# A recommendation model's embedding bags on eight cores: which engine rounds which piece of a table, and when

## What was changed

Pieces are numbered 0, 1, 2 in each table. Before, VectorE rounded pieces 1 and 2 and ScalarE piece 0; now VectorE rounds 0 and 2 and ScalarE 1. VectorE takes piece 0 (rounding and subtraction) one round earlier, in the last round of the table's counting in place of the first round of the next table's. ScalarE rounds its piece seven chunks ahead of the chunk at which it is due, in place of four: piece 1 is due at chunk 5 of the next table, so it is rounded ahead of chunk 14, where piece 0 was rounded ahead of chunk 13.

```diff
-ACT_LEAD = 4
+ACT_LEAD = 7
...
-DVE_ROUNDED = (1, 2)
+DVE_ROUNDED = (0, 2)
...
+def split_step(s):
+
+    return piece_due(split_piece(s)) - (ROUND_CHUNKS if s % SPLITS == 0 else 0)
...
-                while pieces < SPLIT_PIECES and piece_due(split_piece(pieces)) < ROUND_CHUNKS * (r + 1):
+                while pieces < SPLIT_PIECES and split_step(pieces) < ROUND_CHUNKS * (r + 1):
                     take_rest(pieces)
                     pieces += 1
```

## What the kernel has to compute

```python
dense_x = mlp(dense_features, d_w1, d_b1, d_w2, d_b2)             # 512 -> 512 -> 64, relu
pooled = vmap(lambda tbl, idx: take(tbl, idx, axis=0).sum(axis=1))(emb_tables, sparse_features)
# 26 tables of 12500 x 64 (f32), bags of 50 indices
features = concatenate([dense_x, transpose(pooled, (1, 0, 2)).reshape(B, -1)], axis=1)
logits = mlp(features, o_w1, o_b1, o_w2, o_b2)                    # 1728 -> 512 -> 1, relu
```

## Baseline

| | |
|---|---|
| time, median of 3 runs | 660.38 us (656.79 to 660.39) |
| the profiled execution: time, span of its slowest core | 656.97 us, 655.4 us (core 2) |
| spans of the other cores | 649.1 to 654.6 us |
| granted TensorE clock, core 2 | 0.987 |
| busy: PE, DVE, ACT, POOL | 593.6 (91%), 592.4 (90%), 590.7 (90%), 519.1 us (79%) |
| a count chunk's copy on ScalarE | 1492 ns, x384 |
| an indirect gather on GpSimd | 2260 ns, x200 |
| mean busy share of the DMA engines, 101 to 581 us | 0.76 to 0.77 |

### Profiler output for the unedited kernel

One profiled execution on the slowest core, in us unless ns is written; L12 is line 12 of the kernel. 1 busy time (PEld: TensorE's weight loads), 2 busy tenths in 40 slices (PEclk: granted clock), 3 DMA queues, 4 the chain that ended last, 5 costly groups with the idle time before them and its releaser, 6 DMA issues.

```text
span 655.4 us, 15538 instructions; the slowest of 8 cores (649.1 to 655.4 us)
## 1 busy us (share of the span) xinstructions
PE 593.6 (91%) x5936; PEld 484.2 (74%) x5936; DVE 592.4 (90%) x353; ACT 590.7 (90%) x468; POOL 519.1 (79%) x303
## 2 busy tenths in 40 slices
PE   1879889989999999999999999999999999989997
PEld 1657677777687787787787877877877867868766
DVE  8889969999999999999998999999989999999943
ACT  3888889999999999999989999999999999999960
POOL 8889897988787988978877888888788888898110
PEclk9969889999999999999999999999999999999999
DMA  5356777787778698688679777777867777777730
GB/s 149 103 145 173 185 179 199 201 212 202 191 196 211 181 232 201 158 234 207 189 192 239 183 210 193 209 189 202 230 169 201 223 192 189 210 207 187 202 110 1
DMA packets 65306, 122.67 MB, mean 187 GB/s; under 512 B 33063, under 2 KB 34961, under 8 KB 65234
## 3 DMA queue, kind: packets, MB, share of 16 engines
q1 hardware_dynamic: 29778, 85.70, 43.3%
q0 software_dynamic: 33648, 34.28, 26.7%
q10 hardware_dynamic: 1808, 1.71, 1.0%
HBM read 94.04 MB, written 0.00 MB: 143 GB/s over the span
## 4 chain that ended last, share of the span: by engine, by line
DVE 24%; issue 22%; PE 21%; ACT 20%; POOL 7%; DMA 5%; DVEq 0%; ACTq 0%; POOLq 0%
ACT counts L657 14%; DVE hot_high L705 11%; PE acc L493 9%; DVE hot_low L705 7%; PE slots L471 7%; POOL bag_part L434 5%; ACT planes L627 5%; DVE planes L735 3%; PE hidden L540 3%; DMA hot_low<-hot_low 2%; DMA bag_part<-tables,bag_idx_sb 2%; PE acc L498 2%; DVE planes L748 1%; ACT high L603 1%; ACT feat_t L638 1%
## 5 line engine op out<-in xcount | busy, mean ns | idle before, releaser
L657 ACT ACTIVATE counts<-slots 128x1568 fp32r<-128x1568 uint8 x384 | 542.3, 1492 | 39.6 <-PE slots L471 36.2
L434 POOL DMA_INDIRECT bag_part<-tables,bag_idx_sb x200 | 451.9, 2260 | 61.3 <-issue 54.7
L493 PE MATMUL acc<-counts,planes 128*128 128x256 f32 x2030 | 315.9, 297 | 13.5 <-DVE planes L748 11.9
L493 PEld LDWEIGHTS acc<-counts,planes 128*128 128x128 f32 x2030 | 263.4, 191 | 18.3 <-issue 18.2
L471 PE MATMUL slots<-hot_low,hot_high 115*128 115x98 bf16 x3072 | 212.1, 212 | 43.5 <-DVE hot_low L726 13.9
L471 PEld LDWEIGHTS slots<-hot_low,hot_high 115*128 115x128 bf16 x3072 | 159.4, 99 | 118.9 <-issue 105.0
L705 DVE TENSOR_TENSOR hot_high<-iota,high 114x4096 f16<-114x4096 uint16 x96 | 219.4, 2285 | 0.0
L705 DVE TENSOR_TENSOR hot_low<-iota,low 114x3136 f16<-114x3136 uint16 x96 | 172.0, 1792 | 24.7 <-issue 12.8
L748 DVE TENSOR_TENSOR planes<-raw,planes 128x1792 fp32r<-128x1792 f32 (+1 forms) x73 | 147.0, 2013 | 16.2 <-ACT planes L627 11.2
L443 POOL DMA_DIRECT2D hot_low<-hot_low x88 | 82.4, 936 | 37.1 <-DVE hot_low L705 35.5
L498 PE MATMUL acc<-counts,raw 128*64 128x256 f32 x644 | 89.5, 387 | 0.0
(11 more groups left out here) (38 smaller groups left out, 57.1 us busy)
## 6 DMA issues: line engine op xcount, KB each, us to landing
raw<-tables SPq DMA_DIRECT2D x168, 448.0 KB
hot_low<-hot_low POOLq DMA_DIRECT2D x88, 306.2 KB
w<-ow_counted SPq DMA_DIRECT2D x24, 256.0 KB
bag_part<-tables,bag_idx_sb POOLq DMA_INDIRECT x200
idx<-pair_idx SPq DMA_DIRECT2D x12, 114.0 KB
raw<-dw_t ACTq DMA_DIRECT2D x1, 1024.0 KB, 9.1
w<-dense_t ACTq DMA_DIRECT2D x1, 512.0 KB, 6.2
w<-ow_gathered SPq DMA_DIRECT2D x4, 128.0 KB
```

Of the source, the lines that this page charges most:

```text
L434: pool.indirect_dma_start(bag_part[:, i, j * D:(j + 1) * D], None, all_rows, bass.IndirectOffsetOnAxis(ap=bag_idx[:, n:n + 1], axis=0), co ...
L493: mm = pe.matmul(acc[:, 0:NB], planes[:, split % RING, first + r, :, :].rearrange("p s d -> p (s d)").bitcast(F32R), counted_row(t, a, r). ...
L657: act.activation(stored(t, k).bitcast(F32R).rearrange("p a r (i s) -> p a r i s", s=2), src, ACT.Copy) \
```

## On the chip

Run time went up by 3.8%.

The kernel with the change takes 685.63 us in the median of four runs (681.65 to 694.07) against 660.38 us before. Its run of 694.07 us fell in a slower state of the chip, and with fast runs alone the ratio is 1.0375, 95% interval 1.0334 to 1.0415. It is slower by 3.75%, where a gain of 2% was forecast. The profiled execution's slowest core, core 7, has a span of 680.1 us; all eight cores are long (675.3 to 680.1 us), so it is not one core alone that is late.

A forecast was written before the change was run, and what follows sets the result against it. No engine alone bounds the kernel; VectorE's order costs time in 25.28 us tables. Expected 24.75: 0.53 less over 24 tables, 13 us, plus about 1 at the end; 660.4 - 14 = 646.5 us, 8 in 10 between 640 and 657.

The forecast's parts named there:

- VectorE came late in the middle of a table: Tables, 101 to 581 us: order stops TensorE (10.6 us split planes, 7.5 high one-hots) and ScalarE runs dry, 1.0 a table.
- the 14 forecast: Whole kernel: 0.53 us less a table, over 24 tables 13 us, and about 1 us at the end.
- the floor: Per table: 24.2 to 24.3 us, with VectorE and ScalarE both near full; 24.75 expected in place of 25.28.
- the list of what bounds a table: Tables, 101 to 581 us: no engine bounds alone; VectorE works about 24.2 us a table, ScalarE about 24.3; GpSimd not named.
- a service engine's time stays as it is: Not stated in the prediction, which gives GpSimd no time; it says only that the change keeps the amount of work.
- the way to the other side: Table's turn: one-hots and cast 3 us later after heavy round, new wait 0.6 us over the saving, 675 us; slower 0.05.

## Afterwards

### Why the prediction was wrong

The prediction said 646.5 us, 2% faster; the change made the kernel 3.75% slower, 685.63 us against 660.38.

**Main cause.** The change does shorten a table, to 24.25 us from 25.28, but GpSimd, which issues some 8.5 gathers (indirect DMAs) and four casting DMAs for the low one-hots in each table, can't keep that pace. It falls behind, its cast goes out 6.4 us after its data was ready (294.5 to 300.87 us), TensorE waits 3.9 us for it, and the others wait for TensorE; the long table takes 30.85 us. With 160 gathers in place of 200 (part of each gathered bag left out) and all else as changed, the kernel took 633.49 us, TensorE's wait for the cast fell from 24.5 to 0.5 us, and nearly all tables took 24.25.

**Right: VectorE came late in the middle of a table.** The prediction read TensorE's 10.6 us of waits for split planes and 7.5 for high one-hots as the loss, and held that the order, not the amount of work, was at fault. After, these are none and 2.8 us. With 160 gathers in both kernels the change was worth 18.2 us (651.73 to 633.49), more than the 14 forecast.

**Right, and too cautious: the floor.** 24.2 to 24.3 us were worked out from VectorE's and ScalarE's own work, with 24.75 forecast. Undisturbed tables take 24.19 to 24.27.

**Wrong: the list of what bounds a table.** This is the step that failed. The sum took the table's floor, 24.2 to 24.3 us, from VectorE and ScalarE, both near full, and left GpSimd out, whose share of 79% busy looked like slack. It had next to none: between two gathers GpSimd has some 0.3 us without work in every run. From 101 to 581 us before it was busy for 403.2 us (gathers 359.9 and casts 69.2, whose records overlap), and such gaps took 44.1: 447.3 us in the time of 75 casts, at four a table 23.9 us a table, just under the 24.25 hoped for. After the change it is 418.5 + 40.3 us for 72 casts, 25.5 us a table, and that is more than 24.25. Another sign was there: six casts of that stretch already went out 5.3 us late, and one table, at 68 us, took 30.95 us. With fewer gathers alone, the kernel before went to 651.73 us and that table to 25.27.

**Wrong: that a service engine's time stays as it is.** A gather took 1.6 us in the 6.84 us in which VectorE stood still, and 2.8 to 3.3 us (but for one of 1.63) in the busy table ahead of it. The traces show what sets this: a gather that begins in the middle of a VectorE instruction ends about 1.45 us after that instruction's end, in 88 of 98 cases after the change and 86 of 94 before it, so its length depends on where in VectorE's instructions it begins. After the change such gathers had 1.38 us of the instruction ahead of them in the mean, before it 1.21, and more of the gathers were such (98 of 152 for 94 of 160). The mean over all rose to 2455 ns from 2250, and GpSimd had less time and needed more. A late cast is longer too, 1.20 us for 0.60. With VectorE's subtractions nearly left out and all gathers kept, a gather took 1978 ns and the kernel 631.71 us. There the DMA engines moved the same bytes in less time, so it isn't their load; and halving the descriptor memory of the kernel before changed nothing (1.0002). The Trainium skill's page "SBUF — State Buffer", section "Who interferes with whom", says that a VectorE instruction with two SBUF inputs contends with a GpSimd instruction that reads SBUF. The shorter gathers without the subtractions agree with that, 1978 against 2455 ns, and so do the gathers that end some 1.45 us after a comparison or a subtraction, which have two such inputs. But before the change 13 of 14 gathers begun during VectorE's rounding, which has one input, ended 1.46 to 1.48 us after it, so no run here shows that the second input is what matters.

**Half right: the way to the other side.** As the way to a slower kernel, given 1 chance in 20, it was said that VectorE's heavy round directly ahead of a table's turn makes low one-hots and their cast late against TensorE, by 0.6 us a table, for 675 us. The wait was the right one; its reason and size were not. VectorE had the one-hots ready at 294.5 us, 10 us before TensorE ran out of matmuls at 304.9, and GpSimd was late with the cast. With only the swap of the rounded pieces, and VectorE's first piece taken no earlier than before, the kernel took 684.01 us, the same as the whole change.

**Left out: the second price of a wait.** Behind the 3.92 us without a matmul the granted clock is 0.50 until 314 us, and 14 unrounded matmuls take 2.95 us where the next 14 take 1.87. Of the 6.6 us that the long table has over the short one, 3.9 are the wait; the rest, 2.7 us, is mostly the slower clock (the matmuls of the 6 us behind it took some 2.4 us more than their like). So here falling behind and catching up was dearer than the steady, slower pace: 30.85 and 24.25 make a mean of 27.55, against 25.28 before.

**What stays open.** Between 180 and 160 gathers the stalls vanish (659.25 and 633.49 us); where in between wasn't looked for. With 180, four tables of 19 still stalled, though the sum of GpSimd's work and gaps is then only some 23 us a table (402.3 + 37.4 us in the time of 19), so the mean doesn't bound a table alone, and why some rounds with two gathers fall behind and others don't wasn't tested. That gathers begin at worse places because GpSimd is late is read from the timelines, not tried. Nor was it tried to keep all gathers and issue the cast ahead of them.

### What to carry to other kernels

Before an order of work is tightened, add up for every engine its busy time and the gaps that it can't avoid, over a stretch of steady work, and compare that with the period hoped for, not with the one of today: an engine at 79% busy was the next limit at a gain of only 4%. Look above all at the one that issues DMAs for the others, since its instructions can get longer when they begin in the middle of another engine's work, and leave room above the mean: with 23.9 us of 24.25 there was none. And look at one period at a time, for a mean of 27.5 us may be 24.25 and 30.85 in turn, and the short ones show what the change is worth once the new limit is moved.

### What the runs showed of the hardware

- An indirect DMA of 128 rows took GpSimd 1.55 to 1.60 us while VectorE stood still, and all but one 2.8 to 3.3 us in a table in which VectorE never paused; 2455 ns in the mean fell to 1978 when VectorE had 102 of 480 us without work in place of 47.
- Begun with more than 0.6 us of a VectorE instruction still to run, it ended 1.4 to 1.5 us after that instruction in 88 of 98 cases (86 of 94 before the change), with comparisons, subtractions and roundings alike.
- Behind a wait of 3.92 us TensorE's granted clock was 0.50 from 308 to 314 us, though TensorE was busy throughout from 309 us on.
- Halving GpSimd's descriptor memory from 8192 to 4096 bytes left the time at 1.0002 and a gather at 2299 ns against 2260.
